# Attention with the value products in one run, projection weights split in halves, and earlier loads for the second output tile

### What is the reference?

```python
def reference(...):
    x = L0_attn_x
    x = x + _layernorm(_L0_attn_ref(_layernorm(x), w_qkv, b_qkv, w_o, b_o))
    x = x + _layernorm(_L0_ffn_ref(_layernorm(x), gate_w, base_w, base_b, lora_A, lora_B))
    return x

def _L0_attn_ref(x, w_qkv, b_qkv, w_o, b_o):
    qkv = x @ w_qkv.T + b_qkv
    q, k, v = split(qkv)                     # 32, 8 and 8 heads of 32
    q, k = apply_rope(q), apply_rope(k)
    k, v = repeat(k, 4), repeat(v, 4)
    scores = q @ k.T / sqrt(32)              # causal mask at -1e20
    out = softmax(scores) @ v
    return out @ w_o.T + b_o

def _L0_ffn_ref(x, gate_w, base_w, base_b, lora_A, lora_B):
    weights, selected = top_k(x @ gate_w.T, 2)
    w_full = scatter(softmax(weights), selected)         # (b, s, 8)
    lora = einsum('ebsr,eor,bse->bso', x @ lora_A.T, lora_B, w_full)
    return x @ base_w.T + base_b + 2.0 * lora
```

### What was edited?

- In the step of a group, the four value blocks come one after another behind the transpose, and the denominators come between row product 6 and score product 6; score and row products alternate elsewhere.
- The weights of the first projection are loaded and split in two halves of columns (the first 768 for all eight slices, then the other 768), and the first tiles' splits come before all weight splits. The split of the fifth tile moves from behind pair 2 to behind pair 1 of batch 0.
- At the end of attention, the values and inverted denominators of tile 1 are loaded in the step of group 30, into a buffer of their own for the denominators, and are scaled in the step of group 31; the residual input of tile 0 is loaded ahead of five feed-forward weight slices. `den_sb` no longer shares the room of that input. Splits and normalisation at the seam are put in another sequence.

```diff
--- before.py
+++ after.py
@@ -31,6 +31,7 @@
 FFN_COLS = [(0, AGW + 256), (AGW + 256, 384), (AGW + 640, 384)]
 
 PAIRS = 5
+WQ_FIRST = 6 * P
 QCOLS = 2 * PAIRS * P
 VD = KV * HD
 QKV = QCOLS + VD
@@ -99,7 +100,7 @@
 def tile_after(b, p):
 
     if b == 0:
-        return {2: TT, 3: TT + 1, 4: TT + 2}.get(p)
+        return {1: TT, 3: TT + 1, 4: TT + 2}.get(p)
     t = TT * (b + 1) + p
     return t if p < TT and t < NT else None
 
@@ -218,8 +219,10 @@
         m = Map(m.at + SPILL, cd_size + SPILL)
         y = m("y", [P, D])
         x1_at = m.at
+        att = [m("att0", [P, SEQ])]
+        m = Map(x1_at + D * 4, D * 4)
+        att.append(m("att1", [P, SEQ]))
         den_sb = m("den_sb", [P, SEQ])
-        att = [m(f"att{j}", [P, SEQ]) for j in range(2)]
         m = Map(f_at, f_size)
         prob.append(m("prob1", [P, NS, REP, P]))
         f_rest = m.at
@@ -231,6 +234,7 @@
         at_l = m("at_l", [P, KC, P], F32R)
         wf_at = {0: m.at, 1: m.at + 2 * FW * 4}
         m = Map(m.at + 4 * FW * 4, c_at + cd_size - m.at - 4 * FW * 4)
+        den_second = Map(m.at)("den_second", [P, KC, P])
         z = m("z", [P, D])
         x1_last = Map(m.at)("x1_2", [P, D])
         after_x1 = m.at + D * 4
@@ -271,7 +275,7 @@
         half_set = sem("half_set")
         k_ones = sem("k_ones")
 
-        wq_loaded = [sem(f"wq_loaded{c}") for c in range(KC)]
+        wq_loaded = [[sem(f"wq_loaded{c}_{j}") for c in range(KC)] for j in range(2)]
         wq_hi = sem("wq_hi")
         wq_ready = sem("wq_ready")
         first_loaded = [sem(f"first_loaded{j}") for j in range(TT)]
@@ -375,6 +379,10 @@
 
             return bank[RING_BANK["R", n, i]]
 
+        def inverses(t):
+
+            return (den_first, den_second, den_i)[min(t, 2)]
+
         def shift_bank(n):
 
             return bank[RING_BANK["T", n, 0]]
@@ -384,8 +392,9 @@
             def load_first(t):
                 sp.dma_start(x_first[t][:], x[t]).then_inc(first_loaded[t], 16)
 
-            def load_wq(c):
-                sp.dma_start(wq_raw[:, c, :], w_qkv[:, c, :]).then_inc(wq_loaded[c], 16)
+            def load_wq(c, j):
+                cols = slice(WQ_FIRST * j, WQ_FIRST if j == 0 else QKV)
+                sp.dma_start(wq_raw[:, c, cols], w_qkv[:, c, cols]).then_inc(wq_loaded[j][c], 16)
 
             def load_x(t):
                 r = (t - TT) % XRING
@@ -397,8 +406,9 @@
             sp.dma_start(ident[:], ident_h).then_inc(ident_loaded, 16)
             load_first(2)
             load_first(3)
-            for c in range(KC):
-                load_wq(c)
+            for j in range(2):
+                for c in range(KC):
+                    load_wq(c, j)
             sp.dma_start(causal[:], causal_h).then_inc(causal_loaded, 16)
             sp.dma_start(bias_qk[:], b_qk).then_inc(row_loaded, 16)
             sp.dma_start(bias_v[:], b_v[0].partition_broadcast(P)).then_inc(row_loaded, 16)
@@ -521,22 +531,23 @@
                 if t == 0:
                     sp.wait_ge(score_ps, NS * (NG - 3))
                 elif t == 1:
+                    sp.wait_ge(score_ps, NS * (NG - 1))
+                elif t == 2:
                     sp.wait_ge(pv_ps, NG)
                 else:
                     sp.wait_ge(att_scaled, t)
                 sp.wait_ge(inv_stored, 16 * (b + 1))
-                dst = den_first if t == 0 else den_i
+                dst = inverses(t)
                 for h in range(REP):
                     src = inv_scratch[b, :, h, P * (t % TT):P * (t % TT) + P]
                     sp.dma_start(dst[HD * h:HD * h + HD, :, :], src.partition_broadcast(HD)).then_inc(inv_loaded, 16)
 
             def load_res(t):
                 if t == 0:
-                    sp.wait_ge(den_stored, 16 * NG)
                     sp.wait_ge(att_stored[0], 16 * (NG // 2))
                 elif t == 1:
-                    for j in range(2):
-                        sp.wait_ge(att_stored[j], 16 * (NG // 2))
+                    sp.wait_ge(den_stored, 16 * NG)
+                    sp.wait_ge(att_stored[1], 16 * (NG // 2))
                 elif t >= X1:
                     sp.wait_ge(z_step, 9 * (t - X1) + 9)
                 sp.dma_start(x1[t % X1][:], x[t]).then_inc(res_loaded[t % X1], 16)
@@ -572,8 +583,11 @@
                     sp.wait_ge(score_ps, NS * (NG - 2))
                     load_ffn(0)
                 if n == NG - 2:
+                    load_att(1)
+                    load_inverses(1)
                     sp.wait_ge(score_ps, NS * (NG - 1))
                     load_ffn(1)
+            load_res(0)
             sp.wait_ge(pv_ps, NG - 1)
             sp.wait_ge(den_ps, NG - 1)
             load_ffn(4)
@@ -585,11 +599,8 @@
             sp.wait_ge(den_ps, NG)
             load_ffn(5)
             load_ffn(7)
-            load_att(1)
-            load_inverses(1)
             store_att(NG - 1)
             store_den(NG - 1)
-            load_res(0)
             load_res(1)
             load_res(2)
             load_sums(BATCH - 1)
@@ -723,9 +734,10 @@
                                           xt_bank(t, h)[:].rearrange("p (c t) -> p c t", t=P))
                 last.then_inc(xt_hi, 1)
 
-            def wq_to_hi(c):
-                act.wait_ge(wq_loaded[c], 16)
-                nc.scalar.copy(wq_h[:, c, :], wq_raw[:, c, :]).then_inc(wq_hi, 1)
+            def wq_to_hi(c, j):
+                cols = slice(WQ_FIRST * j, WQ_FIRST if j == 0 else QKV)
+                act.wait_ge(wq_loaded[j][c], 16)
+                nc.scalar.copy(wq_h[:, c, cols], wq_raw[:, c, cols]).then_inc(wq_hi, 1)
 
             def rope_to_hi(b, p):
                 k = PAIRS * b + p
@@ -741,11 +753,11 @@
             transposed1(0)
             normalise1(3)
             transposed1(1)
-            wq_to_hi(0)
             transposed1(2)
             transposed1(3)
-            for c in range(1, KC):
-                wq_to_hi(c)
+            for j in range(2):
+                for c in range(KC):
+                    wq_to_hi(c, j)
             normalise1(4)
             normalise1(5)
 
@@ -860,11 +872,11 @@
                     nc.scalar.activation(z[:, cols], z[:, cols], ACT.Identity, bias=ln_nm[1][:],
                                          scale=ln_rs[1][:]).then_inc(z_norm, 1)
 
+            split_att(1)
+            normalise_y(0)
             split_ffn(2)
-            split_att(1)
             copy_values(NG - 1)
             copy_sums(NG - 1)
-            normalise_y(0)
             split_ffn(3)
             split_ffn(4)
             normalise_x1(0)
@@ -917,10 +929,11 @@
                         xt_h[b % 2][part].bitcast(F32), ALU.subtract)
                 last.then_inc(xt_ready, 1)
 
-            def wq_to_lo(c):
-                dve.wait_ge(wq_hi, c + 1)
-                nc.vector.tensor_tensor(wq_l[:, c, :], wq_raw[:, c, :], wq_h[:, c, :].bitcast(F32), ALU.subtract
-                                        ).then_inc(wq_ready, 1)
+            def wq_to_lo(c, j):
+                cols = slice(WQ_FIRST * j, WQ_FIRST if j == 0 else QKV)
+                dve.wait_ge(wq_hi, KC * j + c + 1)
+                nc.vector.tensor_tensor(wq_l[:, c, cols], wq_raw[:, c, cols], wq_h[:, c, cols].bitcast(F32),
+                                        ALU.subtract).then_inc(wq_ready, 1)
 
             def rope_half(b, p, i):
 
@@ -963,13 +976,11 @@
 
             for t in range(TT):
                 stats1(t)
-            lo1(0)
-            lo1(1)
-            wq_to_lo(0)
-            lo1(2)
-            lo1(3)
-            for c in range(1, KC):
-                wq_to_lo(c)
+            for t in range(TT):
+                lo1(t)
+            for j in range(2):
+                for c in range(KC):
+                    wq_to_lo(c, j)
             dve.wait_ge(ident_loaded, 16)
             nc.vector.tensor_copy(ident_r[:], ident[:]).then_inc(const_ready, 1)
             dve.wait_ge(causal_loaded, 16)
@@ -1019,7 +1030,7 @@
             def scale_att(t):
                 dve.wait_ge(att_loaded, 16 * (t + 1))
                 dve.wait_ge(inv_loaded, 16 * REP * (t + 1))
-                nc.vector.tensor_tensor(at_raw[:], at_raw[:], (den_first if t == 0 else den_i)[:], ALU.mult
+                nc.vector.tensor_tensor(at_raw[:], at_raw[:], inverses(t)[:], ALU.mult
                                         ).then_inc(att_scaled, 1)
 
             def split_att(t):
@@ -1146,18 +1157,18 @@
                     project_bias(0, 0)
                 if n == NG - 1:
                     split_ffn(1)
+                    scale_att(1)
                     project_bias(0, 1)
                     y_statistics(0)
+            split_att(1)
             split_ffn(2)
-            scale_att(1)
-            split_att(1)
             residual1(0)
             split_ffn(3)
             split_ffn(4)
+            project_bias(1, 0)
+            lo2(0)
             split_ffn(5)
             split_ffn(6)
-            project_bias(1, 0)
-            lo2(0)
             split_ffn(7)
             for t in range(NT + 1):
```

(5 more changed lines are left out.)

### What did one profiled run look like?

The page is one execution under the profiler, slowest core; times in us unless marked ns, Lnnn a source line. Parts: engine busy times, 40 slices in busy tenths (PEclk is TensorE's granted clock), DMA queues, the critical chain, the costliest instruction groups (busy, mean ns, idle before and its releaser), DMA issues.

```text
span 1128.9 us, 17668 instructions
## 1 busy us (share of the span) xinstructions
PE 1077.6 (95%) x6944; PEld 867.1 (77%) x6944; DVE 612.4 (54%) x1244; ACT 404.4 (36%) x674; POOL 410.4 (36%) x461
## 2 busy tenths in 40 slices
PE   4989999999999999999999995899999999999995
PEld 3879898898866666666666653799999999999995
DVE  7454433434465655556556532766556666656654
ACT  7032322201056666665665662322222222222221
POOL 1072543324346656566665552111111121211210
PEclk8989999999999999999999997899999999999999
DMA  9052331264255665435344425323222222232200
GB/s 361 21 186 94 134 142 71 102 159 124 98 176 149 172 181 141 118 102 149 101 121 111 113 81 170 91 89 90 83 75 75 75 75 75 75 95 92 76 19 37
DMA packets 77489, 127.04 MB, mean 113 GB/s; under 512 B 7648, under 2 KB 46944, under 8 KB 74336
## 3 DMA queue, kind: packets, MB, share of 16 engines
q1 hardware_dynamic: 77408, 125.93, 36.8%
HBM read 85.01 MB, written 40.37 MB: 111 GB/s over the span
## 4 chain that ended last, share of the span: by engine, by line
PE 92%; DVE 2%; DMA 2%; ACT 1%; POOL 1%; issue 1%; SPq 0%; POOLq 0%; DVEq 0%; ACTq 0%
PE bank L1197 19%; PE bank L1199 19%; PE bank L1198 19%; PE bank L1293 9%; PE bank L1307 7%; PE bank L1270 7%; PE bank L1324 4%; PE bank L1273 3%; PE bank L1405 1%; PE bank L1206 1%; DMA q_t<-shift_l 1%; DMA den_i<-inv_scratch 1%; DVE ln_st L898 0%; DVE turn L935 0%; DMA x<-x 0%
## 5 line engine op out<-in xcount | busy, mean ns | idle before, releaser
L954 DVE TENSOR_REDUCE neg_max<-bank 128x1 f32<-128x384 f32 (+3 forms) x352 | 213.8, 637 | 165.6 <-PE bank L1273 165.4
L789 ACT ACTIVATE prob<-bank 128x512 f32<-128x512 f32 x320 | 184.0, 600 | 113.5 <-PE bank L1293 113.5
L618 POOL TENSOR_TENSOR ln_rs<-ln_ve,minus_half 128x1 f32<-128x1 f32 x64 | 62.7, 980 | 420.8 <-DVE ln_mm L903 420.8
L1293 PE MATMUL bank<-q_t,k_t 98*128 98x512 f32 x320 | 145.0, 471 | 1.9 <-DMA q_t<-shift_l 0.9
L1270 PE MATMUL bank<-k_t,q_t 96*128 96x384 f32 (+3 forms) x512 | 136.9, 324 | 0.0
L1197 PE MATMUL bank<-xt_h,wq_h 128*128 128x512 f32 x320 | 128.5, 402 | 5.4 <-DVE xt_l L915 5.4
L659 POOL TENSOR_SCALAR_AFFINE_SELECT prob<-prob 128x512 f32<-128x512 f32 x128 | 82.5, 646 | 135.5 <-ACT prob L789 135.4
L1197 PE MATMUL bank<-wf_h,xt_h 128*128 128x384 f32 (+1 forms) x384 | 129.8, 338 | 1.8 <-DVE z L1108 1.8
L1199 PE MATMUL bank<-wf_l,xt_h 128*128 128x384 f32 (+1 forms) x384 | 130.2, 339 | 0.0
L1198 PE MATMUL bank<-wf_h,xt_l 128*128 128x384 f32 (+1 forms) x384 | 130.0, 339 | 0.0
L1198 PE MATMUL bank<-xt_h,wq_l 128*128 128x512 f32 x320 | 126.4, 395 | 0.0
(11 more groups left out here) (105 smaller groups left out, 1888.0 us busy)
## 6 DMA issues: line engine op xcount, KB each, us to landing
q_t<-q_scratch SPq DMA_DIRECT2D x32, 512.0 KB, 5.1
q_scratch<-turn_h SPq DMA_DIRECT2D x16, 512.0 KB, 2.7
q_scratch<-turn SPq DMA_DIRECT2D x16, 512.0 KB, 2.9
q_t<-q_scratch SPq DMA_DIRECT2D x32, 256.0 KB, 5.3
att_scratch<-att SPq DMA_DIRECT2D x32, 256.0 KB, 2.0
at_raw<-att_scratch SPq DMA_DIRECT2D x16, 512.0 KB, 3.7
x<-x SPq DMA_DIRECT2D x16, 512.0 KB, 4.3
den_i<-inv_scratch SPq DMA_DIRECT2D x60, 128.0 KB, 4.9
```

The source lines that it names most:

```text
L618: nc.gpsimd.tensor_tensor(ln_rs[j][:], ln_ve[j][:], minus_half[:], ALU.pow).then_inc(count, 1)
L789: nc.scalar.activation(prob[n % 2][:, i, :, :].rearrange("p h q -> p (h q)"), bank[3 + (NS * n + i) % 3][:], ACT.Exp, scale=INV_SQRT_HD).t ...
L954: nc.vector.tensor_reduce(neg_max[n % 2][:, heads[0]:heads[-1] + 1, qb], row_bank(n, i)[:, 0:len(heads) * w].rearrange("p (h k) -> p h k", ...
L1293: mm(bank[3 + (NS * n + i) % 3][:].rearrange("p (h q) -> p h q", q=P), k_t[s][0:KROWS + 2, P * kc:P * kc + P], q_t[s][0:KROWS + 2, :, P * ...
```

### How long did it take before?

| what | value |
|---|---|
| time, median of 3 runs | 1130.16 us (1129.71 to 1131.78) |
| the profiled execution: its time, its span | 1130.88 us, 1128.9 us |
| TensorE busy | 1077.6 us (95%) |
| VectorE, ScalarE, GpSimd busy | 612.4, 404.4, 410.4 us |
| TensorE granted clock, mean | 0.983 of full |
| granted clock from 700 to 720 us | 0.70 |
| share of the chain that ended last | TensorE 92%, VectorE 2%, DMA 2% |
| value products (line 1307), 1024 matmuls | 94.8 us busy |

### Faster or slower?

Change in run time: -3.5%.

The changed kernel takes 1090.24 us, the median of four runs from 1086.37 to 1093.06, against 1129.93 us before on the same chip: a ratio of 0.9645, with a 95% interval from 0.9612 to 0.9678. That is about 40 us less, where 50 were forecast less 2. The trace is that of the fastest of the four, 1086.37 us, so it shows 44.6 us less of span.

A forecast was written before the change was run, and what follows sets the result against it. The matrix engine was taken to bound the kernel almost everywhere, busy 1077.6 of 1128.9 us. Attention 25, seam 19 and start 6 us made 50, less 2 for new waits: 1082 us, between 1072 and 1096.

The forecast's parts named there:

- Attention, 25 us: Value products of each group in one run instead of four blocks: about 0.8 us saved in each of 31 groups, 25 us.
- three entries and exits: TensorE's visits to value products in a group: three fewer save perhaps 0.4 to 0.6 us.
- New waits in attention, 2 us: Score products packed more closely in attention: some new waits for exponentials or row maxima, 2 us taken off the gain.
- The strongest way to the other side: Values await previous group's last mask and key sum, 2.5 us in 31 groups: 78 us lost, 1158 us; slower: 0.03.
- Seam, 19 us: Attention to projection: second tile loaded and scaled earlier, shorter wait for the first, clock regained; 19 us saved.
- The first wait: Attention to projection: the 14.1 us wait for the second tile's split goes, the tile being ready when the last denominators end.
- The wait for the normalised first tile: Attention to projection: 5.1 us, behind late loads; shrinks, statistics and normalisation keeping perhaps 2 to 3 us.
- about 3 us that a full clock was to give back: Gap between attention and projection: about 3 us come back, as the clock falls there (0.70 from 700 to 720 us).
- Start, 6 us: Start of the kernel: fifth tile's split moved forward, half-sized first weights and reordered splits; 6 us saved.
- 3.7 us of wait: Start: fifth tile's split moves ahead of the third pair's rotation, which stands behind a store; the 3.7 us wait goes.
- 2 of low clock behind it: Start: some 2 us of low clock after the 3.7 us wait go with it.
- 1 for an earlier first product: Start: half-sized first weights and reordered splits bring the first product perhaps 1 us forward.

### Why was the prediction nearly right, and where it was too high?

The main cause of the measured outcome is the sequence of TensorE's work in a group of attention. With the new sequence alone, put into the kernel before, the kernel took 1107.65 us instead of 1129.19 (ratio 0.9804, 0.9771 to 0.9838), and a group 10.70 us instead of 11.55. With only the earlier loads, scaling and splits at the end of attention (the seam) the ratio was 0.9863, with only the changes of the start (halved weights, the fifth tile earlier) 0.9964, and the product of the three, 0.9635, is what the whole change measured (0.9645) within its interval. Below, a visit is each time that TensorE goes over from other products to value products and back; there were four in a group and now there is one.

**Attention, 25 us: right, in size and in reason.** The prediction read from the old trace that four blocks of value products take 2.71 us apart and 2.29 in one run, and took 0.4 to 0.6 us more for three entries and exits. Its terms add to 0.8 to 1.0 us a group, and it took the lower end, which was luck in part. The group became 0.85 us shorter; of the 0.86 us between four visits and one in otherwise equal kernels, 0.40 lie inside the blocks and 0.42 at entries and exits. Over 31 groups that would be 26.4 us; the stage became 25.0 shorter. That the cost is one of each visit, and not of how score and row products alternate or how ScalarE and VectorE are supplied, runs with other numbers of visits show: with everything else as in the changed kernel, one run of value products makes a group of 10.70 us (the kernel 1090.24), two runs 10.98 (1096.29), four runs 11.56 (1111.55). That is 0.28 to 0.29 us for each further visit, with no idle time of TensorE between. By the forms in the trace the value products are 128 x 32, one for each of four heads, and score, row and mask products have all 128 columns. The Trainium skill's page "TensorEngine Tiling (Array Packing)", section Key Properties, says that changing the tiling mode, and not only the tile, drains the TensorE. The traces show a cost at each change: an entry starts 0.09 us later than where a full product follows, the first full product behind a block occupies 0.05 us more, and the blocks themselves take 0.13 us more for each further visit. That a drain is what happens within those 0.28 us is the page's word; the runs show the price and that it goes with the number of changes.

**New waits in attention, 2 us: 0.8.** The prediction said that TensorE waited for nothing there and kept back 2 us for new waits. It had waited 1.9 us in all, and waits 2.7 in the changed kernel (1.1, 1.0 and 0.6 us), each time at a score product. The strongest way to the other side was a wait of the value products for the last mask and key sum of the group before; no value product and no denominator stands among the waits.

**Seam, 19 us: mis-sized; it was 15.** The forecast's terms add to 19.2 to 20.2 us. The first wait went as forecast (14.1 us to none), since the second tile's values and denominators are loaded and multiplied while TensorE is still busy. Two terms failed. The wait for the normalised first tile was to shrink from 5.1 to 2 or 3 us and became 5.5. The forecast was right that a load set it before: there the residual sum (attention's output added to the input) had waited 5.36 us for its input, and that load no longer holds it. What sets the wait now is a chain that starts only when the first projection ends: statistics, the power that gives one over the deviation (on GpSimd), the first normalisation at 659.58 us, residual sum, statistics, power, second normalisation. Within it the residual sum stood behind VectorE's split of a feed-forward slice, which itself waited for ScalarE's copy of it. With the residual sum put ahead of that split the wait fell from 5.48 to 3.23 us; the other 3.2 are the chain itself, close to the 2 to 3 us of the forecast. So the step that failed is the place of the residual sum in VectorE's list, which the forecast did not price. The second failed term is the clock: of about 3 us that a full clock was to give back, 1.4 came (the first half of the projection took 5.6 us from its first product, before 7.0), because the granted clock fell again behind the remaining wait of 5.48 us, to 0.58 from 671 to 675 us; eight transposes took 1.97 us, as before, and 1.09 in the run with the wait of 3.23 us, where the clock stayed at 1.00. So 14.1 + 1.4 - 0.4 = 15.1 us. The Trainium skill's page "TensorE: Matmul & The Clock Gate", Part 1, says that a gate sets the array's clock, full or half, by how busy the engine has lately been; the granted clock in these rows agrees, as it fell behind a wait. This second loss stood behind the same wait. With the residual sum first it was gone, but the whole stretch from the transposes on was 1.8 us longer in that trace, and its time of 1088.73 us against 1090.24 is no clear difference, as the intervals overlap: what the wait costs in time is not shown.

**Start, 6 us: mis-sized; it was about 4.** The changes of the start alone measured a ratio of 0.9964 (0.9952 to 0.9975). The forecast counted 3.7 us of wait, 2 of low clock behind it and 1 for an earlier first product, which add to 6.7. The first product came 1.5 us earlier (21.0 to 19.5 us), and the sixth tile's transposes at 65.4 instead of 71.7 us, without the wait. But the wait for a tile's split did not vanish: of 3.7 us, 3.0 are back in two pieces at later transposes, and the clock fell behind the second, of 2.43 us (0.53 from 87.1 to 90.2 us). VectorE split the sixth and seventh tiles after idle times of 5.99 and 3.63 us for ScalarE's copies, which stand behind rotations on GpSimd of 1.25 to 1.3 us a step. Moving one tile forward moved the wait to the next. Of the 4.1 us in the trace of the changed kernel, 1.0 is luck as far as the runs show: behind the first product 7 products ran at the lower clock (0.43 us from start to start instead of 0.23) where 12 had, but 11 did with only the changes of the start, and there the stage was 3.0 us shorter.

**The sum.** The forecast of 1082 us was 8 us under the median. In the traces 44.6 us came of the 48, which makes 3.4 us of it. Most of the rest is the spread of the runs: the four runs of the changed kernel lie between 1086.37 and 1093.06 us, and the traced one, the fastest, is 3.9 us under the median. The slowest had a mean granted clock of 0.985 against 0.992 of the fastest, but another with 0.993 took 1089.76, so the clock alone does not explain the spread; that stays open.

### What carries over to other kernels?

Where TensorE goes back and forth between products of 32 columns and full ones, count the visits: here each further one cost 0.28 us, and three fewer in each of 31 groups gave 25 us, in time that the profile counts as busy. Compare the same products in one run and in blocks, start to start, before calling a busy engine full. The denominators are products of 32 columns too and stand by themselves in both kernels; joining them to the values was not tried, and at the same price it would be worth 0.28 x 31, about 9 us, which is an estimate. At a seam, once the longest wait is gone, follow the next chain link by link for work of another kind that stands in its list, and where the granted clock falls behind a wait, add that loss to it.

### What did the runs show of the hardware that was not expected?

- A visit's price is the same for two and for four runs of value products (0.28 and 0.29 us each). Nearly half of it, 0.40 of 0.86 us for three visits, lies inside the blocks, not in the gaps before them.
- The length of a wait does not alone decide on the clock behind it. In the changed kernel a wait of 5.48 us had a granted clock of 0.58 in the four microseconds behind it, but one of 2.43 us at the start had 0.53 in the 3.1 us behind it; with the residual sum put ahead of the weight split, a wait of 3.23 us left it at 1.00, and with the start's changes alone one of 3.90 us, at the seam, had 0.62 in the 4.5 us behind it. What else decides is open.
